# Bilinear attention: keys projected by quads of heads into an even and an odd bank, turned rows moved by DMA, queries projected among the values

### What is the reference?

```python
def apply_rotary(x, cos, sin):
    x1, x2 = (x[..., ::2], x[..., 1::2])
    x_rot = jnp.stack([-x2, x1], axis=-1).reshape(x.shape)
    return x * cos + x_rot * sin
...
q, k, v = heads(h @ Wq), heads(h @ Wk), heads(h @ Wv)   # h: the twice normalised x
q, k = apply_rotary(q, cos, sin), apply_rotary(k, cos, sin)
q = q @ W_bilinear[head]
y = softmax(q @ k.T / 8) @ v
x = x + merge(y) @ Wo
```

### What does the change do?

The keys are projected per quad: the stationary operand of one matmul is the even (then the odd) columns of the weights of four heads, 128 columns with a stride of two, so a bank holds the 32 even or odd features of four heads. The neighbours' weights are not used for the keys. VectorE multiplies a bank, broadcast over two tables, in one instruction of 1024 elements a row; GpSimd adds even and odd products in one instruction of 1024. So one item covers 512 tokens of four heads, and there are 16 items. The rows of a finished quad go to their places in `kT` by eight DMAs of 32 rows x 8 KB each. The bilinear matmul of a pair of heads is cut into four of 32 columns. The queries, and the selection of the core's own tokens, come after the keys: the projections and the bilinear matmuls are put between the value matmuls from piece 10 on, every second piece. ScalarE copies all 32 pieces of values. The memory of `v` is allotted one layer earlier and holds the tables (now four of 128 x 2048, in eight loads), one buffer of turned rows and the products, until the values overwrite them.

```diff
@@ -1891,6 +1891,9 @@
                     new_state(c)
+T_LONG = 2048
 class Ahead:
@@ -1898,11 +1901,21 @@
         self.T = T
         self.mine = T.sb("mine", [P, CORES])
         self.room = T.sb("room", [P, 2 * (NT * P + OWN + CH)])
+        self.v = T.sb("v", [P, NT, P // 16, P])
+        flat = self.v[:, :, :, :].rearrange("p t a f -> p (t a f)")
+        self.tables = flat[:, 0:4 * T_LONG].rearrange("p (k t) -> p k t", k=4)
         part = self.parts()
-        self.cos, self.sin, self.cos_own, self.sin_own = part(NT * P), part(NT * P), part(OWN), part(OWN)
+        self.rotated = [flat[:, 4 * T_LONG:6 * T_LONG].rearrange("p (k t) -> p k t", k=2),
+                        part(2 * T_LONG).rearrange("p (k t) -> p k t", k=2)]
+        self.products = [flat[:, 6 * T_LONG + 4 * CH * n:6 * T_LONG + 4 * CH * (n + 1)].rearrange("p (s k t) -> p s k t", s=2, k=2)
+                         for n in range(2)]
+        self.cos_own, self.sin_own = part(OWN), part(OWN)
         self.wv = part(2 * CH).rearrange("p (n f) -> p n f", n=2)
-        self.loads = [(self.cos, W["ba_cos"]), (self.sin, W["ba_sin"]), (self.cos_own, W["ba_cos_own"]),
-                      (self.sin_own, W["ba_sin_own"]), (self.mine[:, :], W["mine"]), (self.wv, W["ba_wv"])]
+        self.loads = [(self.cos_own, W["ba_cos_own"]), (self.sin_own, W["ba_sin_own"]), (self.mine[:, :], W["mine"]),
+                      (self.wv, W["ba_wv"])]
+        for k, (name, odd) in enumerate((("ba_cos", 0), ("ba_sin", 1), ("ba_sin", 0), ("ba_cos", 1))):
+            for half in range(2):
+                self.loads.append((self.tables[64 * half:64 * half + 64, k, :], W[name].rearrange("(i two) t -> two i t", two=2)[odd]))
     def parts(self):
@@ -1933,7 +1946,7 @@
         wo = S.sb("wo", [P, PAIRS, P])
         gain = S.sb("gain", [P, 1])
         kT = S.sb("kT", [P, PAIRS, T])
-        v = S.sb("v", [P, NT, PAIRS, P])
+        v = ahead.v
         qT = S.sb("qT", [P, PAIRS, OWN])
         layernorm(nc, G, "baln", [(gain[:, :], W["ba_gain"]), (wo[:, :, :], W["ba_wo"])], True, gain=gain[:, 0:1])
         heads(nc, G, W, ahead, kT, qT, v)
@@ -1945,67 +1958,93 @@
     X, UT, X_own, UT_own = G["X"], G["UT"], G["X_own"], G["UT_own"]
     PAIRS = kT.shape[1]
-    CHUNKS = NC + 1
-    HALVES, VRING = 2, 4
...
+    QUADS, KRING, VRING, HALVES, HOME = PAIRS // 2, 3, 4, 2, 8
+    FIRST_QUERY, EVERY, WRING = 10, 2, 4
+    cos_own, sin_own, mine, wv = ahead.cos_own, ahead.sin_own, ahead.mine, ahead.wv
+    tables, rotated, products = ahead.tables, ahead.rotated, ahead.products
     with Stage(nc, "bak") as S:
-        w = [S.sb(f"w{n}", [P, 5, P]) for n in range(2)]
-        by_cos = [S.sb(f"by_cos{n}", [P, CH]) for n in range(2)]
-        by_sin = [S.sb(f"by_sin{n}", [P, CH]) for n in range(2)]
+        wk = S.sb("wk", [P, PAIRS, P])
+        w = [S.sb(f"w{n}", [P, 3, P]) for n in range(WRING)]
+        by_cos, by_sin = S.sb("by_cos", [P, OWN]), S.sb("by_sin", [P, OWN])
         q_turned = S.sb("q_turned", [P, OWN])
...
+        even = [S.ps(f"even{n}", [P, CH]) for n in range(KRING)]
+        odd = [S.ps(f"odd{n}", [P, CH]) for n in range(KRING)]
         q_ps = S.ps("q_ps", [P, CH])
...
+        v_ps = even[0:2] + odd[0:2]
+        q_in = [even[2], odd[2]]
         into = lambda n: v[:, n // HALVES, :, :].rearrange("p a f -> p (a f)")[:, (n % HALVES) * CH:(n % HALVES + 1) * CH]
+        by_parity = lambda tile, parity: tile.rearrange("k a (h i two) -> k two (a h) i", h=2, two=2)[:, parity, :, :]
+        N = QUADS * NC
         with nc.Block() as block:
             @block.sync
             def _(sp):
-                for p in range(PAIRS):
-                    if p >= 2:
...
-                        sp.wait_ge(S("q_ps"), p - 1)
-                    sp.dma_start(w[p % 2][:, :, :], W["ba_w"][p]).then_inc(S(f"weights{p % 2}"), 16)
+                sp.dma_start(wk[:, :, :], W["ba_w"].rearrange("a k n f -> n k a f")[0]).then_inc(S("wk"), 16)
+                for p in range(WRING):
+                    sp.dma_start(w[p][:, :, :], W["ba_w"][p][:, 2:5, :]).then_inc(S(f"weights{p}"), 16)
+                for g in range(QUADS):
+                    sp.wait_ge(S("rotated"), NC * (g + 1))
+                    for h in range(4):
+                        for parity in range(2):
+                            at = 64 * (h % 2) + 32 * parity
+                            sp.dma_start(kT[at:at + 32, 2 * g + h // 2, :],
+                                         rotated[g % 2][32 * h:32 * h + 32, parity, :]).then_inc(S(f"home{g}"), 16)
+                for p in range(WRING, PAIRS):
+                    sp.wait_ge(S("q_ps"), p - WRING + 1)
+                    sp.dma_start(w[p % WRING][:, :, :], W["ba_w"][p][:, 2:5, :]).then_inc(S(f"weights{p % WRING}"), 16)
+                for g in range(QUADS):
+                    sp.wait_ge(S(f"home{g}"), 16 * HOME)
             @block.tensor
             def _(pe):
+                def keys(n):
+                    g, c = n // NC, n % NC
+                    if n >= KRING:
+                        pe.wait_ge(S("products"), 2 * (n - KRING + 1))
+                    for parity, bank in ((0, even), (1, odd)):
+                        mm = nc.tensor.matmul(bank[n % KRING][:, :], by_parity(wk[:, 2 * g:2 * g + 2, :], parity),
+                                              UT[:, c * CH:(c + 1) * CH], start=True, stop=True)
+                    mm.then_inc(S("projected"), 1)
+                def queries(p):
+                    if p == 0:
+                        pe.wait_ge(S("ut_own"), CORES)
+                    pe.wait_ge(S(f"weights{p % WRING}"), 16 * (p // WRING + 1))
+                    if p >= 2:
+                        pe.wait_ge(S("by_own"), 2 * (p - 1))
+                    for kind in range(2):
+                        mm = nc.tensor.matmul(q_in[p % 2][:, OWN * kind:OWN * (kind + 1)], w[p % WRING][:, kind, :], UT_own[:, :],
+                                              start=True, stop=True)
+                    mm.then_inc(S("q_in"), 1)
                 def bilinear(p):
                     pe.wait_ge(S("q_turned"), p + 1)
                     if p:
                         pe.wait_ge(S("qT"), p)
-                    nc.tensor.matmul(q_ps[:, 0:OWN], w[p % 2][:, 4, :], q_turned[:, :], start=True,
-                                     stop=True).then_inc(S("q_ps"), 1)
...
+                    for quarter in range(4):
+                        h, parity = quarter // 2, quarter % 2
+                        mm = nc.tensor.matmul(q_ps[32 * quarter:32 * quarter + 32, 0:OWN], w[p % WRING][:, 2, 64 * h + parity:64 * h + 64:2],
+                                              q_turned[:, :], start=True, stop=True)
+                    mm.then_inc(S("q_ps"), 1)
+                pe.wait_ge(S("wk"), 16)
+                for n in range(N):
+                    keys(n)
+                pe.wait_ge(S("products"), 2 * N)
                 for n in range(HALVES * NT):
                     if n >= VRING:
-                        pe.wait_ge(S("v_act" if n % 2 == 0 else "v_dve"), (n - VRING) // 2 + 1)
+                        pe.wait_ge(S("v"), n - VRING + 1)
                     t = n // HALVES
                     nc.tensor.matmul(v_ps[n % VRING][:, :], UT[:, t * P:(t + 1) * P], wv[:, n % HALVES, :], start=True,
                                      stop=True).then_inc(S("v_ps"), 1)
...
+                    p, m = (n - FIRST_QUERY) // EVERY, (n - FIRST_QUERY) % EVERY
+                    if m == 0 and 0 <= p < PAIRS:
+                        queries(p)
+                    if m == 0 and 0 <= p - 2 < PAIRS:
+                        bilinear(p - 2)
             @block.vector
             def _(dve):
@@ -2017,40 +2056,37 @@
                                                        op0=ALU.mult, op1=ALU.add).then_inc(signal, 1)
                 ahead.wait(dve)
+                for n in range(N):
+                    c = n % NC
+                    dve.wait_ge(S("projected"), n + 1)
+                    if n >= 2:
+                        dve.wait_ge(S("rotated"), n - 1)
+                    for s, bank in ((0, even), (1, odd)):
+                        nc.vector.tensor_tensor(products[n % 2][:, s, :, :], bank[n % KRING][:, :].unsqueeze(1).to_broadcast([P, 2, CH]),
+                                                tables[:, 2 * s:2 * s + 2, c * CH:(c + 1) * CH], ALU.mult).then_inc(S("products"), 1)
+                own(UT_own[:, :], lambda k: UT[:, OWN * k:OWN * (k + 1)], S("ut_own"))
                 for p in range(PAIRS):
...
-                for n in range(1, HALVES * NT, 2):
-                    dve.wait_ge(S("v_ps"), n + 1)
-                    nc.vector.tensor_copy(into(n), v_ps[n % VRING][:, :]).then_inc(S("v_dve"), 1)
+                    dve.wait_ge(S("q_in"), p + 1)
+                    if p:
+                        dve.wait_ge(S("q_turned"), p)
+                    nc.vector.tensor_tensor(by_cos[:, :], q_in[p % 2][:, 0:OWN], cos_own, ALU.mult).then_inc(S("by_own"), 1)
```

(57 more changed lines are left out.)

### What did one profiled run look like?

One profiled execution on the slowest core, in us unless ns is written; L12 is line 12 of the kernel. 1 busy time (PEld: TensorE's weight loads), 2 busy tenths in 40 slices (PEclk: granted clock), 3 DMA queues, 4 the chain that ended last, 5 costly groups with the idle time before them and its releaser, 6 DMA issues. The chain is left out here.

```text
span 1487.8 us, 30981 instructions; the slowest of 8 cores (1472.9 to 1487.8 us)
## 1 busy us (share of the span) xinstructions
PE 1234.5 (83%) x12654; PEld 712.5 (48%) x12654; DVE 997.7 (67%) x1745; ACT 620.1 (42%) x1216; POOL 384.6 (26%) x358
## 2 busy tenths in 40 slices
PE   3776384999996964899999999957995998999974
PEld 1232164988885643433333333334772443555543
DVE  3899626777755267899999888127736655677733
ACT  1111234000001443577788888835761003545433
POOL 1756504322102034322121111110002550344440
PEclk8899577999995775999999999977997899999996
DMA  4000100000001405110000000003001100000001
GB/s 131 0 0 0 31 0 17 4 4 3 4 3 24 57 13 85 37 25 20 2 2 2 2 2 3 2 6 113 1 1 32 36 18 0 1 2 1 2 1 43
DMA packets 19164, 27.08 MB, mean 18 GB/s; under 512 B 6128, under 2 KB 14576, under 8 KB 18512
## 3 DMA queue, kind: packets, MB, share of 16 engines
q1 hardware_dynamic: 17584, 23.14, 6.5%
q0 software_dynamic: 1440, 1.98, 0.9%
HBM read 16.38 MB, written 0.13 MB: 11 GB/s over the span
## 5 line engine op out<-in xcount | busy, mean ns | idle before, releaser
L1410 DVE TENSOR_REDUCE caq_most<-caq_s 128x2 f32<-128x1024 f32 (+3 forms) x320 | 320.5, 1060 | 37.6 <-PE caq_s L1237 21.5
L1326 ACT ACTIVATE caq_pt<-caq_s 128x512 f32<-128x512 f32 (+3 forms) x640 | 299.3, 535 | 72.1 <-PE caq_s L1264 53.5
L1279 PE MATMUL caq_pv<-caq_pt,ca_vh 128*9 128x256 f32 (+2 forms) x2176 | 169.8, 384 | 0.6 <-ACT caq_pt L1326 0.5
L1256 PE MATMUL caq_s<-ca_qs,ca_ks 64*128 64x512 bf16 (+3 forms) x640 | 136.0, 352 | 14.2 <-ACT caq_pt L1326 8.5
L1231 PE MATMUL caq_s<-ca_ks,ca_qs 64*128 64x512 bf16 (+3 forms) x640 | 118.9, 361 | 11.1 <-PEq L40 6.0
L2258 POOL TENSOR_TENSOR ahead_room<-ahead_room 128x512 f32<-128x512 f32 x56 | 77.6, 1386 | 142.2 <-ACT ahead_room L2237 142.2
L2266 DVE TENSOR_REDUCE bas_most<-bas_s 128x2 f32<-128x1024 f32 x64 | 77.8, 1223 | 39.7 <-PE bas_s L2121 39.7
L2237 ACT ACTIVATE ahead_room<-bas_s 128x1024 f32<-128x1024 f32 x64 | 65.5, 1023 | 89.1 <-PE bas_s L2139 89.1
L1387 POOL TENSOR_TENSOR caq_rden<-caq_sums,caq_minus 128x16 f32<-128x16 f32 x16 | 46.5, 2906 | 215.4 <-ACT caq_sums L1347 215.4
L1231 PEld LDWEIGHTS caq_s<-ca_ks,ca_qs 64*128 64x128 bf16 x640 | 32.0, 94 | 109.4 <-DVE caq_most L1410 55.2
L1256 PEld LDWEIGHTS caq_s<-ca_qs,ca_ks 64*128 64x128 bf16 x640 | 49.2, 94 | 66.9 <-ACT caq_pt L1326 54.1
(11 more groups left out here) (412 smaller groups left out, 2498.9 us busy)
## 6 DMA issues: line engine op xcount, KB each, us to landing
ca_qs<-ca_parts SPq DMA_DIRECT2D x42, 64.0 KB
bak_w<-in_ba_w SPq DMA_DIRECT2D x8, 320.0 KB, 2.9
ca_ks<-ca_parts POOLq DMA_DIRECT2D x24, 64.0 KB, 5.2
ca_ks<-ca_parts SPq DMA_DIRECT2D x24, 64.0 KB
m_up<-in_moe_up SPq DMA_DIRECT2D x2, 640.0 KB, 8.2
m_down<-in_moe_down SPq DMA_DIRECT2D x2, 640.0 KB
la_cos<-in_la_cos SPq DMA_DIRECT2D x1, 1024.0 KB, 8.2
la_sin<-in_la_sin SPq DMA_DIRECT2D x1, 1024.0 KB, 11.0
```

The costliest lines, as they stand in the source:

```text
L1256: mm = nc.tensor.matmul(s2[job % RING][:, lo:CH], ks[half(h), 2 * q + a, k * P:(k + 1) * P], qs[half(h), 2 * q + a, c * CH + lo:(c + 1) * ...
L1279: mm = nc.tensor.matmul(pv[h * VW:h * VW + USED, lo:hi], vh[:, k, HEADS * q + h, :], pt[n % SLOTS][:, h, lo:hi], start=k == 0 and lo == 0, ...
L1326: nc.scalar.activation(pt[n % SLOTS][:, 2 * a + h, lo:CH], s2[job % RING][:, lo:CH], ACT.Exp, scale=scale).then_inc(S("emptied"), 1)
L1410: nc.vector.tensor_reduce(most[b % 2][:, 2 * a:2 * a + 2, i, k:k + 1], s1[u % UNITS][:, :, 0:T_.width(u)], AX.X, ALU.max).then_inc(S("max" ...
```

### How long did it take before?

| what | before |
|---|---|
| median of 3 runs | 1494.51 us (1491.87 to 1496.77) |
| the profiled execution | 1489.77 us, span 1487.8 us on its slowest core (core 6) |
| spans of the eight cores | 1472.9 to 1487.8 us |
| granted TensorE clock, share of full speed | 0.892 to 0.907 by core, 0.893 on core 6 |
| busy share of the span, core 6 | PE 83%, VectorE 67%, ScalarE 42%, GpSimd 26% |
| the stage `heads` on core 6 | from about 1136 to about 1250 us |

### What was expected?

TensorE was taken to bound the stage before, VectorE to pace the keys after. Keys 49 plus values with queries 46 made 95 us against 113, a gain of about 18 us: 1476 us, between 1465 and 1488.

### What happened to the run time?

Faster: a run takes 1.2% less time than it did.

The changed kernel took 1478.06 us (median of five runs, 1476.3 us the lowest), the kernel before 1496.18 us in the runs beside it. The ratio is 0.9884, with a 95% interval of 0.9864 to 0.9903: faster by about 17 us. One of the five runs on each side was disturbed and is left out of the ratio. The profiled execution took 1478.06 us, with a span of 1476.3 us on its slowest core, core 5.

A forecast was written before the change was run, and what follows sets the result against it.

The forecast's parts named there:

- Who leads: Keys of the heads stage: TensorE bound them before; after, VectorE sets the pace, about 2.5 us an item, GpSimd just below.
- The keys, forecast 49 us: Start of the heads stage: sixteen items at 2.6 us (42), 5 us for first weights and item, 2 to drain.
- The 2 us to drain: End of the keys: 2 us added after the sixteen items, within the 49 us.
- The transfers, forecast to hide wholly: Turned key rows, 2 MB a quad: 10 us each, the last one hidden under the values.
- The values and queries, forecast 46 us: After the keys: values took 28 us for 32 pieces, bound by TensorE; queries among them add 18 us.
- The queries were put at 18 us: Among the values: eight pairs at 2.3 us, each two projections at 0.65 us and a bilinear product at 1 us.
- The strongest way to the other side: Heads stage: engines or transfers slow each other to 3.8 us an item, quarters cost 13 us more; 127 us, kernel 1508; slower 0.05.
- quarters at full price: Bilinear matmuls among the values: four quarters cost their full 2.6 us, 13 us more, within the slower case.

### Why was the prediction right in its sum, and where its steps missed?

The change made the kernel faster by about 17 us (ratio 0.9884, interval 0.9864 to 0.9903; 1478.06 us), where 18 us and 1476 us were forecast. **The main cause is that the keys are projected once instead of twice.** With the changed kernel's key projections issued twice again, the stage took 12.3 us longer (96.2 to 108.5 us) and the kernel was level with the one before (0.9982, 0.9945 to 1.0019). With the neighbour projections taken out of the kernel before, its stage got 12.1 us shorter (111.5 to 99.4 us). Those are two measurements from opposite sides of one part of a 15.3 us shorter stage. That the sum came out so close is in part luck, as the steps below show.

**Who leads.** The prediction said that TensorE bound the keys before, that VectorE would set the pace after, at 2.5 us an item, and that GpSimd would be just below. The first part was right. The second was right in size and not in kind. A product of 1024 elements takes 1.22 us and an addition 2.36, where a linear step from the 256 and 512 wide forms (418 and 691 ns; 729 and 1267 ns) had given 1.24 and 2.35. But products start 1.14 to 1.17 us apart, so VectorE alone would need about 2.3 us an item, no more than GpSimd. The measured 2.45 us is the pace of the two together: with two buffers of products between them, each waits 0.2 to 0.3 us for the other in every two items.

**The keys, forecast 49 us, measured 49.9.** The total hides four misses. Sixteen items at 2.45 us are 39.2 us, not 42; the forecast had taken 2.6 us, though its own products gave 2.5. The 2 us to drain do not exist, since the values wait for VectorE's products only. Against these 5 us, the first product started 8.0 us into the stage and not 5: the load of all key weights, 512 KB, let the first matmul start at 4.3 us instead of 2.9, and the first item took TensorE another 3.7 us at 0.57 of the full clock. And 2.5 us went to the wait that follows.

**The transfers, forecast to hide wholly, cost 2.5 us of the keys.** This is the step that failed. It gave each quad's 2 MB 10 us and looked only at the last quad, which does hide under the values. But there are two buffers of turned rows, and the third quad needs the first one back: GpSimd could start it only 12.3 us after the first quad's transfers began, while a quad takes 9.8 us. With the same traffic and no such wait the keys took 47.4 us instead of 49.9, as long as with the transfers left out (47.6), so the traffic slows no engine of the keys. The whole stage was 4.6 to 4.7 us shorter in these two runs (96.2 to 91.6 and 91.5 us). The other 2.2 us lie in the values and go with the clock. In the profiled execution of the change it fell to between 0.81 and 0.87 (over 5 us) later in the values on six cores; on the two where it did not, the values took 44.2 and 45.0 us, against 44.0 in those runs. Nothing here shows that the wait brought this fall about.

**The values and queries, forecast 46 us, measured 46.2.** Here errors cancel. The queries were put at 18 us. Leaving them out made the stage 14.5 us shorter (96.2 to 81.7 us), and the values 12.8 and 12.9 us shorter on the two cores without the later fall of the clock, so 13 is the better figure for the queries themselves. The bilinear product in four quarters of 32 columns takes 0.66 us a pair (5.3 us for eight), as much as one whole product before, where 1 us was taken: the quarters ran beside each other. The Trainium skill, "TensorEngine Tiling (Array Packing)", section "Tiling Modes", states that the four tiles of the 128 x 32 mode operate independently; the trace agrees.

The error the other way is the clock, where 28 us for the values had assumed full speed throughout. TensorE stood idle for 5.3 us for the last products and then worked at 0.50 of its full clock for the first 3.5 us on all eight cores. With five matmuls put in the gap it worked at 1.00 from the first piece on, and values and queries took 42.2 to 42.3 us on every core. On the two cores without the later fall that is 2.0 and 2.8 us less, the price of the start; in the median it is 4.0 us less, and about half of that is the later fall, which this run did not have. With the key projections issued twice, seven cores began the values near half clock and took 43.7 to 43.9 us, and one kept the full clock and took 42.2 us. The Trainium skill, "TensorE: Matmul & The Clock Gate", Part 1, describes half clock as the default that activity releases; the runs agree, at 0.50 behind the gap and 1.00 when it was filled.

**The strongest way to the other side,** engines or transfers slowing one another and quarters at full price, did not come about: no product or addition of the keys got longer beside 216 GB/s of transfers.

With the keys as they are, then, about 2.5 us are lost to the buffer wait and 2 to 3 us to the start of the values; a kernel with both mended was not tried. Two things stay open. One is whether the later fall of the clock, up to 3 us on a core, belongs to the change or to this one execution. The other is how the remaining 3 us of gain divide among the wider instructions, the selection of own tokens moved from the keys and the queries moved into the values. Against the kernel before without its neighbour projections, the change has 19.5 us less in the keys and 16.4 us more in the values.

### What carries over to other kernels?

Halving the work of the engine that leads gains only up to the next limit: count everything that the second engine does in that stretch, not only the instruction that pairs with it. Two engines of nearly the same speed with two buffers between them run a little slower than either alone (here 2.45 us an item against 2.3 each). For a ring that is emptied by DMA, compare the time from the first issue to the last landing with the time to fill the other buffer, for every turn and not the last alone. When one loop must drain before the next starts, price TensorE's gap twice: the wait, and the slower clock behind it. Before a difference between two kernels is put down to the edit, read the granted clock core by core: here the two cores on which it did not fall later on gave 2 to 2.8 us where the median gave 4.0.

### What was not expected of the hardware?

The selection of the core's own tokens, a VectorE instruction with both tensor operands in SBUF (the core's own memory), was stretched beside GpSimd's additions, where the products, which read one operand from PSUM (the memory that matmuls write), were not. The tile of the selection mask on core 5, after (duration ns min/median/max, first and last start):

```profile
L2055 DVE SCALAR_TENSOR_TENSOR UT_own<-UT,ahead_mine,UT_own x7: 483/485/2445, 1193.7 to 1198.8; 128x256 f32<-128x256 f32 x7
L2055 DVE SCALAR_TENSOR_TENSOR X_own<-X,ahead_mine,X_own x7: 484/485/829, 1234.1 to 1237.5; 128x256 f32<-128x256 f32 x7
```

The median is about 485 ns in both, but one of the first seven took 2445 ns, 1960 more, while GpSimd's last two wide additions (2.35 us each) ran from 1191.2 us on. The worst of the later seven, when GpSimd had only additions of about 0.76 us left, took 829 ns. With the transfers left out the same thing shows on core 3: the first of the seven starts at 1183.60 us, while the last addition runs (1183.38 to 1185.76 us), and takes 2.44 us. It looks as if such an instruction waits until an addition is over; that was not tested apart.

It cost nothing here, since the queries need that tile only from the eleventh piece of the values on. And five extra matmuls, work that is thrown away, made the stage shorter, by 2.8 and 2.1 us on the two cores on which no later fall of the clock blurs the comparison.
